# Moving the zero fills of a count table, and adding up its rows on VectorE, in a four-layer graph network

## The chip, the core and the metric

The kernel runs on one core of a Trainium2 chip. It is one program with five instruction streams: TensorE (PE), VectorE (DVE), ScalarE (ACT), GpSimd (POOL) and SyncE (SP, which here only issues DMAs). The metric is the device time of one execution in microseconds, and lower is better.

## The reference

There are 1250 nodes with 1024 features and 21250 edges, each with one of 8 types. Four layers follow each other, each as `x = layernorm(x + layer(x))`:

```python
# layer 0: graph convolution with symmetric degree normalisation, plus self loops
h = x @ W.T + b;  out = segment_sum(norm[:, None] * h[col], row)
# layer 1: two SAGE layers
h = relu(x @ W_self0 + mean(x[src] -> dst) @ W_neigh0 + b0)
out = h @ W_self1 + mean(h[src] -> dst) @ W_neigh1 + b1
# layer 2: graph attention with 4 heads on 256 features (down, attention, up)
e = einsum(leaky_relu(xl[src] + xr[dst]), att);  alpha = softmax of e over each dst
out = segment_sum(alpha * xl[src]) @ W_up
# layer 3: relational convolution and a gate
u = x @ root + bias
for r in range(8):
    mask = (edge_type == r)
    sums = segment_sum(x[src] * mask, dst)
    cnt = segment_sum(mask, dst)
    u = u + (sums / maximum(cnt, 1)) @ weight[r]
z = concat(u, x) @ w_gate + b_gate
out = tanh(u) * z + x * (1 - z)
```

## The kernel before, in words

The kernel turns the graph into dense matrices of edge counts, so that each aggregation is a matmul. Two kinds of tables are built in DRAM. `T0` is three copies of a 1280 x 1250 table of all edges, which are added together later. `TR` is one table of 10240 x 1250 floats (51.2 MB), a block of 1250 rows for each of the 8 edge types: row = source node, column = target node.

A table is first filled with zeros by DMAs that SyncE issues. Then GpSimd adds the edges to it with `add_counts`: 167 indirect DMAs, each of which adds 128 values to 128 addresses (repeated edges are summed beforehand by `equal_keys` on TensorE and VectorE, which also writes the addresses `adr`). An add into TR waits until the one before has landed. The adds into T0 go round three tables, so each waits for the one three before it.

GpSimd's queue holds, in this order: the 167 adds into T0; the 167 adds into TR (L1670 for both); for the attention layer 167 x 2 gathers of rows of XL and XR (L1707, tiles gl and gr), which wait for `xl_out`, the landing of all rows of XL and XR; and between them, eight tiles behind, 167 scatters of the edges' logits into EM (L1697), which wait for `ee`. After these come products for the softmax.

SyncE's queue holds, in this order: the fills of T0; the loads of x and W of layer 0 (`paced`); the 80 fills of TR (`zero_w` to 128 rows each, tied to the adds into T0 by `t0_add[ORDER[t]](t)`); the 30 loads of slabs of T0, which become the matrix `bp`; the stores of `bp` to BD; the loads of x (`load_x`, L1823), of which the later ones wait for the turn of an earlier row block (`xT`) and its store to X1; then, in the first SAGE layer, the loads of weights (`load_weights`, L1844), and from its second quarter on the fills of EM, 2.56 MB each. A SAGE layer has 4 quarters of 256 output columns. In each, TensorE computes ten tiles `hn` (24 matmuls each, with the neighbour weights, wb0) and then ten tiles `so` (24 with the self weights, wb1, and 20 with the matrix am).

In the attention layer VectorE works on batches of five gathered tiles (four instructions, the last a `tensor_reduce` to `ee`), and after each of the first 16 batches runs `beside(b)`, which waits for round b of TensorE's and ScalarE's precomputation for the last layer (`wa`, `xw`, `wat`; tile wb_t) and prepares the weights of round b + 2. The softmax's maxima (`mx`, L1043) are reduces over `eb[:, :, h]`, in which the four heads lie next to each other.

The relational layer runs over 16 half-relations (`HALVES`): relation rel, and half h of the target columns (640, then 610). ScalarE copies the ten blocks of TR's counts of a half-relation to `a16[n % 2]` in float16. Then TensorE makes, for each of 8 feature blocks f, the product `agg` of the node features (two float16 parts, xh and xo) with the ten blocks in two chunks of columns (384 and 256 or 226); after f = 0 it makes `cnt`, ones times the ten blocks, which gives the number of edges in each column on all partitions. Then, for o in range(8), it multiplies with the relation's weights in 24 matmuls per chunk (L582). VectorE evicts `agg` into `ml`, turns `cnt` into the reciprocals `ib`, scales and adds each chunk of the output (`tmp`, `acc`), and after each o subtracts the high part of weights two tiles ahead (`low3`, L1146). PSUM tiles are taken from eight banks in rotation.

Of the kernel before, what the change touches and what calls it, by code (L numbers as in the profile page):

```python
# [5 lines left out]
F32 = mybir.dt.float32  # L6
# [113 lines left out]
def program(nc, x, xt, src, dst, ety, w0, b0, ws0, wn0, bb0, ws1, wn1, bb1, rmsw, wdown, wl, wr, att, wup, wupt,  # L120
            wrel, root, bias, wgate, bgate, out):
    ctx = ExitStack()
    with ctx:
# [35 lines left out]
        tr_fill, em_fill = [landed(f"tr_fill{i}") for i in range(2)], landed("em_fill")  # L159
# [23 lines left out]
        zero_w = at("zero_w", [128, N], F32, 200.46875)  # L183
# [96 lines left out]
        tmp = [at(f"tmp{i}", [128, 384], F32, 8.5 + 1.5 * i) for i in range(3)]  # L280
        ib = at("ib", [128, 640], F32, O + 180.25)
        rsb = at("rsb", [128, N], F32, O + 182.75)
        gs = at("gs", [128, 2, 2, 640], F32R, O + 93)
        ws = [at(f"ws{i}", [128, 2, 2, 128], F32R, kb) for i, kb in enumerate((O + 103, 15.5, O + 168.25, 8.5, 10.5, 13))]
        ones_h = at("ones_h", [128, 128], F16, 16.75)
        graw = at("graw", [128, 2, 640], F32, O + 88)
# [20 lines left out]
        def tensor(pe):  # L307
# [278 lines left out]
            for n, (h, rel) in enumerate(HALVES):  # L586
                av = a16[n % 2]
                w.wait_ge(*A("a16", n, 9))
                for f in range(8):
# [5 lines left out]
                    if f == 0:  # L595

                        for c, (o0, cn) in enumerate(HC[h]):
                            ps = psum.take("cnt", n, c)
                            w.wait_ge(*V("ones_h"))
                            w.wait_ge(*psum.empty("cnt", n, c))  # L600
                            sum_of(ps[:, 0:cn], [(ones_h[0:ROWS[k], :], av[0:ROWS[k], k, o0:o0 + cn])
                                                 for k in range(NT)]).then_inc(*P.tick("cnt", n, c))
# [63 lines left out]
        def vector(dve):  # L666
# [71 lines left out]
            for k in range(NT):  # L738
# [7 lines left out]
                if k == 9:  # L746
                    for f in tr_fill:
                        w.wait_ge(*f("tr"))
# [347 lines left out]
            w.wait_ge(*wu_in("wu"))  # L1096

# [44 lines left out]
            w.wait_ge(*P("root", 15, 384))  # L1142

# [7 lines left out]
            dve.tensor_copy(ones_h[:, :], ones[:, :]).then_inc(*V.tick("ones_h"))  # L1151
# [6 lines left out]

            turn = [0]
            for n, (h, rel) in enumerate(HALVES):  # L1160
# [15 lines left out]
                for o in range(8):  # L1176
# [18 lines left out]
                    if n == 15 and o == 2:  # L1195
                        load_g(0)
            V.at["u",] = V.n
# [61 lines left out]
        def scalar(act):  # L1259
# [263 lines left out]
            def load_counts(n, k):  # L1523
# [3 lines left out]
                if n == 1:  # L1527
                    w.wait_ge(*P("root", 15, 384))
                    w.wait_ge(*V("gs", 1))
                elif n > 1:  # L1530
# [112 lines left out]
        def gpsimd(pool):  # L1643
# [15 lines left out]
            pool.memset(zero_w[:, :], 0.0).then_inc(*G.tick("zero_w"))  # L1659
# [14 lines left out]
            for t, n in enumerate(ORDER):  # L1674
# [7 lines left out]
                add_counts(T0[n], 0, t, TPAD * N - 1).then_inc(*t0_add[n].tick(t))  # L1682
            for s in t0_add:
                s.at["last",] = s.n
            for f in tr_fill:
                w.wait_ge(*f("tr"))
# [83 lines left out]
        def sync(sp):  # L1770
            w = Waits(sp)

            def fill(table, value, r0, r1):
                u = value.shape[1]
# [365 lines left out]
```

## Time and profile before

| what | value |
|---|---|
| median of three runs | 4223.73 us (4222.12 to 4232.81) |
| the profiled execution | 4222.12 us |
| its span, first to last instruction | 4220.4 us |
| TensorE busy | 3403.1 us (81%) |
| VectorE busy | 1729.3 us (41%) |
| GpSimd busy | 1209.3 us (29%) |
| ScalarE busy | 817.6 us (19%) |
| moved by DMA | 453.36 MB, 107 GB/s over the span |
| chain that ended last | TensorE 71%, GpSimd 8%, DMA 7%, issue 5% |

Busy shares are means over stages that have different limits. The table says which engine has the most work; which one sets the end has to be read stage by stage.

### The profile page before, as it was taken

The numbers are of one execution on the slowest core, as the hardware profiler recorded it, in microseconds if no ns is written. First come the engines' busy times: TensorE is split into PE (matmuls) and PEld (weight loads), VectorE is DVE, ScalarE is ACT, GpSimd is POOL, SyncE is SP. The second block draws the span as 40 slices with busy tenths as digits, with TensorE's granted clock in tenths as the row PEclk, the third lists the DMA queues.
The fourth block names the chain that finished last, engine by engine and source line by source line (L and its number), as shares of the span: only waits on it lengthen the run. The fifth ranks groups of instructions, "written<-read, shape, count | busy, mean of one in ns | idle before, by whom it ended". The sixth has DMA issues, their size and how long they took to land.

```text
span 4220.4 us, 55150 instructions
## 1 busy us (share of the span) xinstructions
PE 3403.1 (81%) x23302; PEld 3023.2 (72%) x23302; DVE 1729.3 (41%) x3831; ACT 817.6 (19%) x1239; POOL 1209.3 (29%) x948
## 2 busy tenths in 40 slices
PE   5790499999997687800049799999999999999987
PEld 5450379999996576700048588888888888888887
DVE  8650642224234332333258633333333333333366
ACT  0000131112012111100058322222222222222124
POOL 2678333223320555577755200000000000000021
PEclk8895699999998787855579899999999999999999
DMA  8687735564223333222246422222222222222132
GB/s 203 145 224 204 269 82 117 134 130 109 48 75 100 124 115 99 90 74 66 66 172 225 135 70 71 70 71 70 71 73 70 82 76 77 78 76 70 52 120 94
DMA packets 245125, 453.36 MB, mean 107 GB/s; under 512 B 82108, under 2 KB 150451, under 8 KB 243371
## 3 DMA queue, kind: packets, MB, share of 16 engines
q1 hardware_dynamic: 140534, 360.51, 26.0%
q0 software_dynamic: 74080, 52.74, 7.9%
q10 hardware_dynamic: 30262, 36.59, 2.5%
q8 instruction: 182, 2.98, 0.3%
q14 instruction: 67, 0.54, 0.0%
HBM read 303.99 MB, written 145.74 MB: 107 GB/s over the span
## 4 chain that ended last, share of the span: by engine, by line
PE 71%; POOL 8%; DMA 7%; issue 5%; ACT 4%; DVE 3%; SPq 1%; another core or an unknown queue 1%; POOLq 0%; ACTq 0%; DVEq 0%
PE ps L313 43%; PE ps L582 24%; PE ps L379 2%; POOL EM L1697 2%; POOL gr L1707 2%; ACT pb L1486 2%; POOL gl L1707 2%; POOL T L1670 2%; DMA T<-cnt,adr 2%; DMA T<-zero 2%; PE ps L318 1%; DMA slab<-T 1%; ACT pt L1503 1%; DMA xin<-in_x_t 1%; DMA ar<-TR 1%
## 5 line engine op out<-in xcount | busy, mean ns | idle before, releaser
L582 PE MATMUL ps<-mh,whl 128*128 128x384 f32 (+2 forms) x4608 | 999.2, 308 | 20.7 <-DVE gs L1156 14.4
L582 PEld LDWEIGHTS ps<-mh,whl 128*128 128x128 f32 x4608 | 774.7, 190 | 21.2 <-issue 14.5
L582 PE MATMUL ps<-ml,whl 128*128 128x384 f32 (+2 forms) x2304 | 707.5, 307 | 0.0
L313 PE MATMUL ps<-a,xh 128*128 128x384 f16 (+5 forms) x2560 | 682.3, 296 | 0.0
L313 PE MATMUL ps<-a,xo 128*128 128x384 f16 (+5 forms) x2560 | 679.6, 296 | 0.0
L313 PE MATMUL ps<-wb,xth 128*128 128x256 f32 (+1 forms) x2560 | 460.7, 282 | 7.2 <-DVE xtl L860 5.2
L1745 POOL TENSOR_TENSOR graw<-graw,rsb 128x1280 f32<-128x1280 f32 (+1 forms) x2 | 5.9, 2928 | 1571.6 <-DMA graw<-GD 1571.6
L582 PEld LDWEIGHTS ps<-ml,whl 128*128 128x128 f32 x2304 | 437.9, 190 | 0.0
L1670 POOL DMA_INDIRECT TR<-cnt,adr x167 | 274.6, 1644 | 533.5 <-DMA TR<-cnt,adr 495.1
L313 PEld LDWEIGHTS ps<-wb,xth 128*128 128x128 f32 (+1 forms) x2560 | 389.2, 186 | 8.3 <-DVE xtl L860 5.4
L313 PE MATMUL ps<-wb,xtl 128*128 128x256 f32 (+1 forms) x1280 | 358.6, 280 | 0.0
L318 PE MATMUL ps<-ident,pb 128*128 128x128 f32 (+3 forms) x400 | 51.5, 278 | 368.4 <-POOL pb L1722 368.4
L1184 DVE TENSOR_TENSOR tmp<-ps,ib 128x384 f32<-128x384 f32 (+2 forms) x256 | 123.7, 483 | 502.7 <-PE ps L582 502.7
L1166 DVE TENSOR_TENSOR ml<-ps,mh 128x384 fp32r<-128x384 f32 (+2 forms) x256 | 122.6, 479 | 481.0 <-ACT mh L1267 481.0
L313 PEld LDWEIGHTS ps<-a,xo 128*128 128x128 f16 (+1 forms) x2560 | 250.4, 98 | 90.8
L313 PEld LDWEIGHTS ps<-a,xh 128*128 128x128 f16 (+1 forms) x2560 | 249.1, 97 | 91.7
L318 PEld LDWEIGHTS ps<-ident,pb 128*128 128x128 f32 (+3 forms) x400 | 45.4, 148 | 369.3 <-POOL pb L1722 369.3
L1670 POOL DMA_INDIRECT T<-cnt,adr x167 | 260.4, 1559 | 139.9 <-DMA T<-cnt,adr 74.8
L1267 ACT ACTIVATE whl<-wraw 128x1024 fp32r<-128x1024 f32 x160 | 169.3, 1060 | 633.9 <-PE ps L582 622.7
L313 PE MATMUL ps<-xth,whl 128*128 128x416 f32 (+1 forms) x768 | 232.1, 374 | 42.0 <-issue 41.9
L1267 ACT ACTIVATE mh<-ps 128x384 fp32r<-128x384 f32 (+2 forms) x256 | 110.3, 431 | 733.5 <-PE ps L313 733.5
L313 PEld LDWEIGHTS ps<-wb,xtl 128*128 128x128 f32 (+1 forms) x1280 | 239.6, 187 | 0.0
(243 smaller groups left out, 5448.3 us busy)
## 6 DMA issues: line engine op xcount, KB each, us to landing
wraw<-in_L_gnn_weight SPq DMA_DIRECT2D x128, 512.0 KB, 3.5
TR<-zero_w SPq DMA_DIRECT2D x80, 625.0 KB
EM<-neg SPq DMA_DIRECT2D x10, 2500.0 KB
ar<-TR SPq DMA_DIRECT2D x72, 320.0 KB
eb<-EM SPq DMA_DIRECT2D x9, 2500.0 KB, 9.6
ar<-TR SPq DMA_DIRECT2D x72, 305.0 KB
slab<-T SPq DMA_DIRECT2D x27, 625.0 KB, 5.4
T<-zero SPq DMA_DIRECT2D x20, 625.0 KB
```

Source lines behind the costliest of these rows:

```text
L313: i = pe.matmul(ap, l, r, start=(q == 0), stop=(q == len(pairs) - 1))
L318: ins = pe.transpose(o, i, q)
L379: ins = pe.matmul(ps[0:r, :], bp[0:ROWS[k], k, 128 * i:128 * i + r], y[0:ROWS[k], k, 512 * j:512 * j + 512], start=(k == 0 and q == 0), st ...
L582: ins = pe.matmul(ps[:, 0:cn], l, r, start=(q == 0), stop=(q == len(pairs) - 1))
L1166: dve.tensor_tensor(ml[:, f, o0:o0 + cn], psum.at("agg", n, f, c)[:, 0:cn], mh[:, f, o0:o0 + cn].bitcast(F32), ALU.subtract).then_inc(*t)
L1184: dve.tensor_tensor(tmp[q][:, 0:cn], psum.at("wm", n, o, c)[:, 0:cn], ib[:, o0:o0 + cn], ALU.mult).then_inc(*psum.taken_out(V, "wm", n, o, c))
L1267: return act.activation(o, i, ACT.Copy).then_inc(*A.tick(*key))
L1486: act.activation(pb[n][0:r, :], eb[a][0:r, :, h], ACT.Exp, bias=mx[0:r, a, h:h + 1]).then_inc(*A.tick("exp", i, h))
L1503: act.activation(pt[n][:, :, 0:r], four(psum.at("pt", i, h, k0), r), ACT.Copy).then_inc(*t)
L1670: return pool.indirect_dma_start(out=flat, out_offset=bass.IndirectOffsetOnAxis(ap=adr[:, n, t:t + 1], axis=0), in_=cnt[:, n, t:t + 1], in ...
L1697: pool.indirect_dma_start(out=diag, out_offset=bass.IndirectOffsetOnAxis(ap=adr[:, 0, t:t + 1], axis=0), in_=ee[:, t, :], in_offset=None, ...
L1707: pool.indirect_dma_start(out=to[a][:, m, :], out_offset=None, in_=table, in_offset=bass.IndirectOffsetOnAxis(ap=ei[:, row, t:t + 1], axis ...
```

## The change

Three things change together.

The zeros of TR are written elsewhere in SyncE's queue, and in other pieces. The 80 fills of 128 rows from the 1250-wide tile `zero_w` go, with their waits. In their place `zero_counts(c)` writes 640 rows from the 250-wide tile `zero`, 16 times: c = 0 to 6 between the loads of x, c = 7 to 15 in the first quarter of the first SAGE layer. GpSimd still waits for all fills before its first add into TR. VectorE's wait for the fills at k == 9 goes, as `bp` no longer shares memory with `zero_w`.

The ten blocks of a half-relation's counts are added up on VectorE before TensorE sees them. `total_counts(n)` waits for the last block of `a16`, reduces over the ten blocks into `asum`, copies it to float16 (`ash`) and keeps the rest in `asl`. It runs once before the loop and then within half-relation n, after o == 6, for n + 1. TensorE's `cnt` is ones times `ash` plus ones times `asl`: 4 matmuls for each half-relation in place of 20.

Because the reduce reads all 128 partitions of the last block, which has 98 rows, that block is set to zero once in either buffer (`pad`), and ScalarE's first copies into each buffer wait for that.

```diff
@@ tensor
                     if f == 0:
                         for c, (o0, cn) in enumerate(HC[h]):
                             ps = psum.take("cnt", n, c)
-                            w.wait_ge(*V("ones_h"))
+                            w.wait_ge(*V("as", n))
                             w.wait_ge(*psum.empty("cnt", n, c))
-                            sum_of(ps[:, 0:cn], [(ones_h[0:ROWS[k], :], av[0:ROWS[k], k, o0:o0 + cn])
-                                                 for k in range(NT)]).then_inc(*P.tick("cnt", n, c))
+                            sum_of(ps[:, 0:cn], [(ones_h[:, :], ash[:, o0:o0 + cn]),
+                                                 (ones_l[:, :], asl[:, o0:o0 + cn])]).then_inc(*P.tick("cnt", n, c))
@@ vector
-                if k == 9:
-                    for f in tr_fill:
-                        w.wait_ge(*f("tr"))
...
+            dve.memset(a16[0][:, 9, :], 0.0).then_inc(*V.tick("pad", 0))
...
             w.wait_ge(*P("root", 15, 384))
+            w.wait_ge(*gd_out("gd"))
+            dve.memset(a16[1][:, 9, :], 0.0).then_inc(*V.tick("pad", 1))
...
             low3(0)
             low3(1)
-            dve.tensor_copy(ones_h[:, :], ones[:, :]).then_inc(*V.tick("ones_h"))
+            dve.tensor_copy(ones_h[:, :], ones[:, :]).then_inc(*V.tick())
+            w.wait_ge(*V.now())
+            dve.tensor_copy(ones_l[:, :], ones[:, :]).then_inc(*V.tick())
+
+            def total_counts(n):
+                u = HW[HALVES[n][0]]
+                w.wait_ge(*A("a16", n, 9))
+                w.wait_ge(*V.now())
+                dve.tensor_reduce(out=asum[:, 0:u], in_=a16[n % 2][:, :, 0:u].rearrange("p k d -> p d k"), axis=AX.X,
+                                  op=ALU.add).then_inc(*V.tick())
+                w.wait_ge(*V.now())
+                dve.tensor_copy(ash[:, 0:u], asum[:, 0:u]).then_inc(*V.tick())
+                w.wait_ge(*V.now())
+                dve.tensor_tensor(asl[:, 0:u], asum[:, 0:u], ash[:, 0:u], ALU.subtract).then_inc(*V.tick("as", n))
...
+            total_counts(0)
             turn = [0]
             for n, (h, rel) in enumerate(HALVES):
...
                     low3(s + 2)
                     if n == 15 and o == 2:
                         load_g(0)
+                    if n < 15 and o == 6:
+                        total_counts(n + 1)
@@ gpsimd
-            pool.memset(zero_w[:, :], 0.0).then_inc(*G.tick("zero_w"))
...
-            for f in tr_fill:
-                w.wait_ge(*f("tr"))
+            w.wait_ge(*tr_fill("tr"))
             for t in range(ET):
                 w.wait_ge(*tr_add.now())
@@ sync
-            w.wait_ge(*G("zero_w"))
-            for c in range(80):
-                f, t = tr_fill[c % 2], 40 + 3 * c // 2
-                w.wait_ge(*f.now())
-                w.wait_ge(*t0_add[ORDER[t]](t))
-                fill(TR, zero_w, 128 * c, 128 * c + 128).then_inc(*f.tick("tr"))
...
+            def zero_counts(c):
+                fill(TR, zero, 640 * c, 640 * c + 640).then_inc(*tr_fill.tick("tr"))
+
             for i in range(NX):
                 load_x(i)
             for i in range(NT):
@@
                     load_x(i + 3)
+                if i < 7:
+                    zero_counts(i)
@@
             load_weights(0, 1, 0)
             for q in range(4):
                 for i in range(NT):
+                    if q == 0 and i < 9:
+                        zero_counts(7 + i)
                     if q > 0 and i in (1, 4, 7):
```

## Rows read from the trace of the kernel before

**Rows 1.** Stages of the span: busy us of each engine (instructions), clock, DMA share, GB/s.

```profile
418.00:480.00 62.00, 12.65 (x27) 7.49 (x27) 34.23 (x43) 0.00 (x0) 20.76 (x11) 0.50 0.89 296
...
1367.00:1785.00 418.00, 312.37 (x1500) 275.46 (x1501) 131.50 (x128) 53.16 (x92) 248.88 (x243) 0.82 0.35 108
1785.00:2150.00 365.00, 16.50 (x86) 16.05 (x85) 110.57 (x78) 2.32 (x5) 264.92 (x258) 0.52 0.23 64
...
2412.00:4020.00 1608.00, 1607.85 (x11539) 1414.20 (x11540) 598.53 (x959) 336.76 (x533) 3.10 (x1) 1.00 0.22 73
```

**Rows 2.** Chain of waits from 1760 to 2175 us, by line.

```profile
by line: issue 24.2%; POOL EM L1697 22.9%; POOL gr L1707 20.1%; POOL gl L1707 17.6%; another core or an unknown queue 5.6%; DMA nb<-BD 3.7%; DMA EM<-ee,adr 1.5%; ACT pb L1486 1.2%; POOL pb L1722 0.7%; PE ps L318 0.5%; ACT xw_t L1464 0.4%; D
```

**Rows 3.** Timeline of GpSimd: start, us, instruction, idle before it and what ended it.

```profile
418.27 1.56 POOL L1670 DMA_INDIRECT TR<-cnt,adr  x1 [0.30 <-issue]
...
1224.53 1.56 POOL L1670 DMA_INDIRECT TR<-cnt,adr  x1 [2.28 <-DMA TR<-cnt,adr]
1366.95 1.02 POOL L1707 DMA_INDIRECT gl<-XL,ei  x1 [140.87 <-DMA XR<-xrn]
```

**Rows 4.** GpSimd's idle time at L1670 from 230 to 418 us: us, times.

```profile
  DMA T<-cnt,adr: 11.2, 21
```

**Rows 5.** DMA from 47 to 98 us, in the fills of T0.

```profile
DMA packets 13265, 11.63 MB, mean 228 GB/s; under 512 B 1728, under 2 KB 13248, under 8 KB 13261
```

**Rows 6.** Timeline of SyncE's DMA issues.

```profile
491.28 72.39 SPq L1823 DMA_DIRECT2D zt<-in_x  x10
...
647.30 1.46 SPq L1844 DMA_DIRECT2D wp<-in_L_gnn_W_neigh  x2
673.76 1.46 SPq L1844 DMA_DIRECT2D wp<-in_L_gnn_W_self  x2
...
836.05 32.51 SPq L1776 DMA_DIRECT2D EM<-neg  x4
```

**Rows 7.** Timeline of VectorE: the first use of x's last row block.

```profile
588.34 0.75 DVE L815 SCALAR_TENSOR_TENSOR zt<-ps,dis,zt 98x512 f32<-98x512 f32 x1 [2.27 <-PE ps L379]
```

**Rows 8.** Chain of waits in order of time, in the first SAGE layer: start, us, what.

```profile
648.47 293.54 PE ps L313 x2480
```

**Rows 9.** Two stretches of the adds into TR (busy us and count), one add of GpSimd's timeline.

```profile
675.00:880.00 205.00, 52.36 (x33) 1.00 0.73 164
900.00:1200.00 300.00, 110.84 (x70) 0.98 0.32 74
...
1084.36 1.56 POOL L1670 DMA_INDIRECT TR<-cnt,adr  x1 [2.24 <-DMA TR<-cnt,adr]
```

**Rows 10.** Timeline of VectorE: the first split of wb_t.

```profile
1426.64 0.42 DVE L1010 TENSOR_TENSOR wb_t<-ps,wb_t 128x256 fp32r<-128x256 f32 x1 [18.21 <-issue]
```

**Rows 11.** Chain of waits in order of time, in the relational layer.

```profile
2511.12 44.15 PE ps L313 x340
...
2610.10 46.26 PE ps L313 x340
2656.36 56.29 PE ps L582 x384
```

**Rows 12.** Reduces, grouped by line and shape: count, busy us, mean ns, idle before.

```profile
L1043 DVE TENSOR_REDUCE mx<-eb 128x1 f32<-128x1250 f32 x36 | 88.0, 2451 | 29.9 <-DMA eb<-EM 29.9
...
L1030 DVE TENSOR_REDUCE ee<-gl 128x20 f32<-128x1280 f32 x33 | 49.0, 1486 | 1.1
...
L986 DVE TENSOR_REDUCE ed<-zg 128x4 f32<-128x256 f32 x9 | 3.8, 420 | 0.3
```

**Rows 13.** Timeline of VectorE about the start of half-relation 2.

```profile
2604.08 1.22 DVE L1146 TENSOR_TENSOR whl<-wraw,whl 128x1024 fp32r<-128x1024 f32 x1
...
2617.22 0.56 DVE L1172 TENSOR_SCALAR ib<-ps 128x384 f32<-128x384 f32 x1 [0.79 <-PE ps L313]
```

**Rows 14.** TensorE's waits from 2370 to 2440 us: total, times, longest.

```profile
PE ps L313 <- DVE ones_h L1151: 9.2, 1, 9.2
```

More of the change, by code:

```diff
@@ L158, in program @@
         paced = [landed(f"paced{i}") for i in range(2)]
-        tr_fill, em_fill = [landed(f"tr_fill{i}") for i in range(2)], landed("em_fill")
+        tr_fill, em_fill = landed("tr_fill"), landed("em_fill")
         t0_add, tr_add = [landed(f"t0_add{i}") for i in range(3)], landed("tr_add")
@@ L182, in program @@
         neg = at("neg", [128, 250], F32, 2)
-        zero_w = at("zero_w", [128, N], F32, 200.46875)
         bc = at("bc", [128, D], F32, 3)
@@ L280, in program @@
         tmp = [at(f"tmp{i}", [128, 384], F32, 8.5 + 1.5 * i) for i in range(3)]
+        asum = at("asum", [128, 640], F32, 13)
         ib = at("ib", [128, 640], F32, O + 180.25)
@@ L284, in program @@
         ws = [at(f"ws{i}", [128, 2, 2, 128], F32R, kb) for i, kb in enumerate((O + 103, 15.5, O + 168.25, 8.5, 10.5, 13))]
+        ash = at("ash", [128, 640], F16, 15.5)
+        asl = at("asl", [128, 640], F32R, 13)
         ones_h = at("ones_h", [128, 128], F16, 16.75)
+        ones_l = at("ones_l", [128, 128], F32R, 17)
         graw = at("graw", [128, 2, 640], F32, O + 88)
@@ L1526, in load_counts @@
                 w.wait_ge(*tr_in[q](NT * n + k))
[L1527 to L1530, printed above, removed]
+                if n < 2:
+                    w.wait_ge(*V("pad", n))
+                else:
                     w.wait_ge(*P("agg", n - 2, 7, 1))
@@ L1681, in gpsimd @@
                 w.wait_ge(*V("adr", 0, min(t // 17 * 17 + 16, ET - 1)))
-                add_counts(T0[n], 0, t, TPAD * N - 1).then_inc(*t0_add[n].tick(t))
-            for s in t0_add:
-                s.at["last",] = s.n
-            for f in tr_fill:
-                w.wait_ge(*f("tr"))
+                add_counts(T0[n], 0, t, TPAD * N - 1).then_inc(*t0_add[n].tick("last"))
+            w.wait_ge(*tr_fill("tr"))
             for t in range(ET):
@@ L1773, in fill @@
             def fill(table, value, r0, r1):
-                u = value.shape[1]
-                n = (r1 - r0) // 128 * (table.shape[1] // u)
-                return sp.dma_start(table[r0:r1, :].rearrange("(p a) (b f) -> p (a b) f", p=128, f=u),
-                                    value[:, None, :].broadcast_to([128, n, u]), allow_slow_non_contiguous=False)
+                n = (r1 - r0) // 128 * (table.shape[1] // 250)
+                return sp.dma_start(table[r0:r1, :].rearrange("(p a) (b f) -> p (a b) f", p=128, f=250),
+                                    value[:, None, :].broadcast_to([128, n, 250]), allow_slow_non_contiguous=False)
             def bias_rows(v):
@@ L1889, in x1_for @@
                         w.wait_ge(*em_fill("em"))
+                        w.wait_ge(*tr_fill("tr"))
                         for b in range(5):
```

## The prediction

> **What bounds the kernel now.** I first cut the span into stages, to see which engine is full in which [rows 1]. From 2412 to 4020 us TensorE is busy 1608 of 1608 us: this is the relational layer's loop over 16 half-relations, and each column of matmul taken out of it counts. From 1785 to 2150 it is busy 16.5 of 365 us, GpSimd 265 of 365. The chain of waits says what sets the time there: GpSimd's gathers (gl, gr) and scatters (EM) and the time between their issues [rows 2]. So the second thing to look for is whatever lies ahead of the gathers in GpSimd's queue, and that is the 167 scatter-adds into TR. GpSimd's timeline [rows 3] has them from 418.3 to 1226 us, then 140.9 us of idle time until the rows of XR have landed, and the first gather at 1367.0. This idle time is all the slack that the adds have.
>
> **Part 1: the zero fills of TR move behind the first adds.** Before, 80 fills ran beside the scatter-adds into T0. Now 16 fills of 3.2 MB (10240 x 1250 x 4 bytes in all, 51.2 MB) stand in SyncE's queue between loads, 7 between the loads of x and 9 in the first quarter of layer 0. The adds into TR can't start before the last has landed.
>
> What leaving brings: in the T0 adds from 230 to 418 us, 21 waits for a landing sum to 11.2 us, of which 0.3 us each is the usual step between two adds, so 4.9 us go [rows 4]. The slab loads that follow no longer share the transfer engines with TR adds; I put 3 us on that. Together 8 us earlier (bounds 0 and 15).
>
> What arriving costs hangs on the rate. While zeros were written in the same 1000-byte pieces, the core moved 228 GB/s in all [rows 5], so a fill takes 14.1 us. Four EM fills of 2.56 MB held SyncE 32.5 us at their issue [rows 6]: a full queue, in which a load waits for the fills ahead of it. I step through it:
> - Loads of x start at 491.3 [rows 6], now 483. With BD's rows ahead of them (6.25 MB) and x0 to x3 (2 MB) at about 285 GB/s (the slab stage moved 296, in longer pieces [rows 1]), the first fill lands near 515. Then each row block brings one load of x (0.52 MB, 2.3 us), one fill (14.1) and one store of X1 (2.3): 18.7 us against the 10.2 us that TensorE takes. x9 lands at 515 + 2.3 + 5 x 18.7 = 611. VectorE wanted it at 588.3 [rows 7]. That is 23 us late, and layer 0 starts 23 us late, near 640.
> - Fills 7 to 10 stand ahead of the two loads issued at 647.3, fills 11 to 15 ahead of those issued at 673.8 [rows 6]. Four fills end at 696 and their weights at 701, in time (quarter 1 would start near 721). Five more, and some 3 us of other stores, end at 775: the last fill. The weights of the self part follow at 780 and are split at 785. When they are wanted follows from the chain of layer 0 [rows 8]: 2480 matmuls in 293.5 us are 0.118 each, the first 240 of a quarter 28.4 us and the other 440 52.1. The first 240 of the layer ran to 648.5, 31.5 after 617.0; so 640 + 31.5 + 52.1 + 28.4 = 752, and TensorE stands 33 us. Layer 0 then ends 56 us later than before, and so would XR land: 1423 instead of 1367.
> - The adds start at 775. From 900 to 1200 us 70 of them took 300 us, 4.29 each; beside the EM fills, from 675 to 880, 33 took 205, which is 63 us more than at 4.29 [rows 9]. The EM fills now lie after 775, so inside the adds as before: 167 x 4.29 + 63 = 779. The quickest pace is 3.8 us (1.56 busy and 2.24 waiting, the third of rows 9), which gives 634 + 63 = 697; the pace of the whole run before, 808 us for 167, gives 808.
> - The adds end at 775 + 779 = 1554, later than XR (1423). The gathers start 187 us later than at 1367.
>
> What is given back: before, the first split of the XW weights (wb_t) came 60 us after the first gather [rows 10], as VectorE and TensorE had the wmean, wus and first XW round still ahead. After, these are done before the first gather, and that split comes some 22 us behind it. TensorE's 16 rounds, to which the first 16 batches are tied, so run 38 us ahead. I take 35 us as regained (bounds 0 and 60). Sum of part 1: +187 - 35 = +152 us.
>
> **Part 2: the counts are added up on VectorE.** For each half-relation TensorE multiplied ones with ten blocks in two chunks, 20 matmuls. Now it does 4. A pair of chunks costs 46.26/170 = 0.272 us (640 columns) or 44.15/170 = 0.260 (610), and in fp32r 56.29/192 = 0.293 [rows 11]. Ten pairs become one of each kind: 2.16 and 2.04 us less, in 16 half-relations 33.6 us. This lies on the full engine and counts whole, if the sums are ready.
>
> They come from one tensor_reduce over a16 with the summed index outermost in memory: neighbours in the order of reading stand 1280 bytes apart, 6400 elements a lane (6100 in the other half). The trace has two kinds of reduce [rows 12]: with elements side by side, 1280 take 1486 ns and 256 take 420, so 1.04 ns each and 153 ns fixed; with elements 16 bytes apart (mx), 1250 take 2451, so 1.84 each. Ours is like mx. 6400 x 1.84 + 153 = 11.9 us, 6100 give 11.4. At 1.04 they would be 6.8 and 6.5. The copy and the subtraction that follow, at 1.04 ns and 0.15 fixed, are 1.6 us, with handing over 1.7.
>
> The reduce stands in VectorE's queue after the whl subtraction of o = 6; ahead of half-relation 2 this starts at 2604.1 and ends at 2605.3. TensorE comes to its counts some 1.8 us (ten matmuls of 384 columns and the handing over) before their first eviction at 2617.2, at 2615.4 [rows 13]. The sums are ready at 2605.3 + 11.9 + 1.7 = 2618.9: TensorE waits 3.5 us. Where 6100 elements are summed I put 3.1. So 15 times 3.3 = 50 us. At 1.04 ns they would be ready at 2613.8, in time, and no wait is left. Behind the reduce VectorE's evictions of o = 7 and the first agg chunks queue up, some 5 us of work, and eight banks hold more than 10 us of matmuls, so no second wait. For the first half-relation nothing hides the sums: TensorE already waited for VectorE there, until ones_h, 9.2 us [rows 14], and now stands 11.9 + 1.7 + 0.2 = 14 us longer (8.7 at 1.04). The rest costs nothing: two memsets and the second ones of 0.2 us, the zero_w memset on GpSimd before the first fill had landed. Sum of part 2: -33.6 + 50 + 14 = +30 us.
>
> A rule bears on this size. The Trainium skill, "VectorE: DVE Perf Modes", section on the perf-mode tier table, has tensor_reduce in the 1x mode for every type, and by one element a cycle at 0.96 GHz 6400 elements would be 6.7 us; the sum by that is the -25 us of the first rival. The same skill's "SBUF — State Buffer" (Door 1) says that each access in a new 16-byte line pays a penalty, which is the side of the mx rows.
>
> **Sum.** The profiled execution took 4222.1 us (span 4220.4), 1.6 us below the median of 4223.7. 4222 + 152 + 30 = 4404; I say 4405.
>
> **Rivals.**
> - *The reduce runs at 1.04 ns.* Part 2 becomes -33.6 + 8.7 = -25, the time 4349. For it: both reduces are the same operation, and 16 bits an element is less to read than mx has. Against it: mx and the exponentials from the same 16-byte grid are both slow.
> - *The adds keep their quick pace.* 775 + 697 = 1472, gathers 105 us late, the time 4322. For it: with the layers shifted, the last third of the adds runs where little else is moved. Against it: 4.29 was the mean over a stretch with no fills.
> - *The queue is worse than I think.* Fills at 200 GB/s or held by SyncE's own issue end near 800, the adds take 808: gathers 241 us late, the time 4456. For it: SyncE was held in rows 6. Against it: 228 GB/s was measured beside adds.
> - *What was moved stays hidden, and the kernel is faster.* If the gathers still started on XR's landing and the layers didn't stand, 8 us at the start and part 2 at its better price would give 4222 - 8 - 25 = 4189. The point that decides is the last fill's landing: it must be at 1367 - 779 = 588 us, and nine fills are issued only behind layer 0's first loads, past 610.
>
> **How the numbers follow.** Forecast 0.50; quick reduce 0.15; quick adds 0.13; worse queue 0.14; hidden 0.04; and 0.04 for something in between that ends near the old time, half of it within 0.3%. The range reaches from below the quick adds (4322, less some of what is regained) to above the worse queue: 4290 to 4495. A change under 0.3% (13 us) can't be told from none here. Slower 0.94, same 0.02, faster 0.04.
>
> **What would show it.** TR adds begin near 775 and end near 1554, with no idle time of GpSimd before the first gather; TensorE stands some 33 us in quarter 1 of layer 0; VectorE's reduce has 11 to 12 us; a half-relation's wait for asl of about 3 us, and 14 in the first. Wrong would be: gathers that begin at XR's landing, or adds whose pace at the end is far from 4.3 us.

## The result and the profile after

| what | before | after |
|---|---|---|
| median of four runs each | 4224.90 us (4222.12 to 4232.81) | 4360.03 us (4358.53 to 4362.73) |
| the profiled execution | 4222.12 us | 4343.69 us |
| its span | 4220.4 us | 4341.9 us |

The changed kernel is slower: the ratio is 1.0318, with a 95% interval of 1.0300 to 1.0335. The forecast was 4405 us, with a range of 4290 to 4495. The ratio and its interval are worked out from the single runs, here and below, and can differ by 0.1% from the quotient of the two medians. The profiled execution of after lies 16 us below the median of its runs; where such a difference comes from is the subject of the last pair of experiments.

First the stages, from the windows of the changed kernel (columns as in [rows 1]: window and its length, then busy us and instructions of PE, PEld, DVE, ACT and POOL, the granted clock, the DMA share, GB/s).

```profile
470.00:620.00 150.00, 119.93 (x584) 96.55 (x582) 75.00 (x204) 51.63 (x95) 0.00 (x0) 0.89 1.00 273
620.00:980.00 360.00, 327.31 (x2720) 326.50 (x2720) 77.08 (x141) 50.44 (x100) 57.97 (x37) 0.95 0.85 188
...
1882.00:2248.00 366.00, 0.00 (x0) 0.00 (x0) 104.34 (x73) 0.00 (x0) 271.33 (x265) 0.50 0.22 63
2510.00:4141.00 1631.00, 1584.08 (x11281) 1390.95 (x11282) 791.32 (x1007) 336.75 (x533) 3.61 (x1) 0.99 0.21 72
```

The reader is to see three things. The transfers are full from 470 to 620 us and beyond, where the fills now are. The stage of the gathers and scatters (third line) has the same shape as before and lies 98 us later. And in the relational layer (last line) VectorE has 791 us of work where [rows 1] had 599, while TensorE, which was busy without a gap, now has some 47 us of idle time.

GpSimd's timeline answers to [rows 3] (start, us, instruction, and the idle time before it with what ended it).

```profile
753.40 1.56 POOL L1686 DMA_INDIRECT TR<-cnt,adr  x1 [344.80 <-DMA TR<-zero]
...
1532.44 1.56 POOL L1686 DMA_INDIRECT TR<-cnt,adr  x1 [2.25 <-DMA TR<-cnt,adr]
1534.30 1.03 POOL L1720 DMA_INDIRECT gl<-XL,ei  x1 [0.30 <-issue]
...
2245.76 0.97 POOL L1710 DMA_INDIRECT EM<-ee,adr  x1 [1.91 <-DMA EM<-ee,adr]
```

The adds begin at 753.4, when the last fill has landed, and the last one starts 779 us later. The 140.9 us of idle time before the first gather have shrunk to the step of 0.3 us: the gathers now follow the adds and no longer XR. They start at 1534.3 instead of 1367.0, 167.3 us later. The last scatter into EM starts at 2245.8 instead of 2147.3, 98.5 us later. So 68.8 us of the delay are regained in between.

SyncE's timeline over layer 0 answers to [rows 6].

```profile
617.60 1.46 SPq L1854 DMA_DIRECT2D wp<-in_L_gnn_W_self  x2
619.11 37.08 SPq L1788 DMA_DIRECT2D TR<-zero  x4
656.23 14.93 SPq L1854 DMA_DIRECT2D wp<-in_L_gnn_W_neigh  x2
671.20 61.15 SPq L1788 DMA_DIRECT2D TR<-zero  x5
732.40 12.80 SPq L1854 DMA_DIRECT2D wp<-in_L_gnn_W_self  x2
```

SyncE itself is held at the issues of the fills, 61.2 us for five. The first of the five took 0.6 us and the others 14.3 to 16.5 each (the last of them heads the chain below), about the time in which one fill is moved; I read that as a full queue. The self weights of quarter 1, issued at 673.8 before, are issued at 732.4. TensorE's waits from 560 to 1000 us (total, times, longest) show whom that hits.

```profile
PE ps L316 <- DVE hlo L924: 30.7, 1, 30.7
PE ps L321 <- ACT zt L1311: 17.7, 2, 14.8
```

The wait named by hlo ends at 758.2. The chain of waits tells what was behind it.

```profile
718.10 14.26 SPq L1788
732.40 12.23 SPq L1854
744.67 10.84 DMA wp<-in_L_gnn_W_self
755.54 1.06 ACT wb L1285
756.63 1.23 DVE wb L849
757.85 0.34 DVE hlo L924
758.24 220.71 PE ps L316 x1848
```

This is a fill's turn in the queue, then the load of the weights, then their two-part split. The hlo named by the wait had only the last third of a microsecond in it.

The reduces and what follows them, grouped by shape, answer to [rows 12] (count, busy us, mean ns of one, idle before).

```profile
L1161 DVE TENSOR_REDUCE asum<-a 128x640 f32<-128x6400 f16 x8 | 90.2, 11273 | 0.3
L1042 DVE TENSOR_REDUCE mx<-eb 128x1 f32<-128x1250 f32 x36 | 88.0, 2451 | 30.0 <-DMA eb<-EM 30.0
L1161 DVE TENSOR_REDUCE asum<-a 128x610 f32<-128x6100 f16 x8 | 86.7, 10832 | 0.3
...
L1166 DVE TENSOR_TENSOR asl<-asum,ash 128x640 fp32r<-128x640 f32 x8 | 6.6, 826 | 0.3
...
L1164 DVE CAST ash<-asum 128x640 f16<-128x640 f32 x8 | 3.9, 494 | 0.3
```

One half-relation's start in the chain of waits of the relational layer, where [rows 11] had matmuls alone:

```profile
2713.27 1.15 DVE whl L1148
2714.44 11.33 DVE asum L1161
...
2725.80 0.50 DVE ash L1164
...
2726.33 0.84 DVE asl L1166
...
2727.21 40.53 PE ps L316 x284
```

VectorE's reduce has become a link in the chain. TensorE's waits from 2480 to 4160 us sum up what it costs, against the 9.2 us of [rows 14].

```profile
PE ps L316 <- DVE asl L1166: 56.1, 16, 21.8
```

### The profile page after: what moved, and what is told of

It is laid out like the page before. It is cut to its first block, busy times and chain, and to the rows that moved or that the text cites. A ratio compares the mean times of both kernels' runs of the same rounds, so it can differ in the third digit from the quotient of the medians.

```text
span 4341.9 us, 54544 instructions
## 1 busy us (share of the span) xinstructions
PE 3352.6 (77%) x23046; PEld 3000.1 (69%) x23046; DVE 1920.7 (44%) x3882; ACT 813.8 (19%) x1239; POOL 1208.1 (28%) x947
## 4 chain that ended last, share of the span: by engine, by line
PE 55%; POOL 13%; DMA 11%; DVE 8%; issue 7%; ACT 3%; SPq 2%; POOLq 0%; ACTq 0%; DVEq 0%
PE ps L316 30%; PE ps L585 21%; DVE asum L1161 4%; POOL EM L1710 4%; POOL gr L1720 3%; POOL gl L1720 3%; POOL T L1686 3%; DMA TR<-cnt,adr 2%; DMA EM<-ee,adr 2%; DMA T<-zero 2%; PE ps L382 2%; ACT pb L1504 2%; SPq L1788 1%; PE ps L321 1%; DMA slab<-T 1%
## 5 line engine op out<-in xcount | busy, mean ns | idle before, releaser
L585 PEld LDWEIGHTS ps<-mh,whl 128*128 128x128 f32 x4608 | 774.9, 190 | 21.0 <-issue 14.5
L316 PE MATMUL ps<-wb,xth 128*128 128x256 f32 (+1 forms) x2560 | 463.7, 283 | 37.8 <-DVE hlo L924 30.7
L1021 DVE TENSOR_TENSOR gl<-gl,gr 128x1280 f32<-128x1280 f32 (+1 forms) x34 | 50.0, 1471 | 564.3 <-DMA gr<-XR,ei 564.3
```

The lines of the kernel that those rows point to most:

```text
L316: i = pe.matmul(ap, l, r, start=(q == 0), stop=(q == len(pairs) - 1))
L585: ins = pe.matmul(ps[:, 0:cn], l, r, start=(q == 0), stop=(q == len(pairs) - 1))
```

## The experiments

All times are medians. Each kernel is compared with the kernel before on the same chip: 4232.84 us beside `fills_only`, `counts_only`, `half_adds` and `side_by_side`, 4228.71 beside `gathers_later`, `running_sum`, `both_better` and `fills_by_gpsimd`, 4223.78 beside the last pair. "Stage" is the time from the start of the first gather to the start of the last scatter into EM, and "relational" that from the split of whl ahead of the first half-relation to the wait for WW at its end (before: 2397.91 to 4023.30, 1625.4 us; after: 2496.10 to 4144.55, 1648.5).

### The two parts alone

`fills_only` is the kernel before with the moved fills, the counts by 20 matmuls:

```diff
+                if i < 7:
+                    zero_counts(i)
...
+                    if q == 0 and i < 9:
+                        zero_counts(7 + i)
```

> The kernel before with the zero fills of TR moved as in the change, and the counts multiplied as before. Theory (late adds hold the gathers): the last scatter into EM comes some 98 us later than before, as in the changed kernel, and nothing of it comes back, so the time is that of the changed kernel less 23 us: about 4337 by the median, 4321 in the profiled execution. Rival (most of the loss comes from the counts on VectorE, or the two parts make each other worse): within 60 us of before.

Measured: 4345.24 us, ratio 1.0270 (1.0233 to 1.0306). The adds run from 749.6 to 1532, the first gather starts at 1532.4, the stage takes 739 us, the relational layer 1626.2. The time is near the expected one, but the last scatter comes 124 us later than before and not 98: the gathers start as in after, and the stage is 27 us longer than there.

`counts_only` has the fills where they were, and the sums on VectorE:

```diff
-                            sum_of(ps[:, 0:cn], [(ones_h[0:ROWS[k], :], av[0:ROWS[k], k, o0:o0 + cn])
-                                                 for k in range(NT)]).then_inc(*P.tick("cnt", n, c))
+                            sum_of(ps[:, 0:cn], [(ones_h[:, :], ash[:, o0:o0 + cn]),
+                                                 (ones_l[:, :], asl[:, o0:o0 + cn])]).then_inc(*P.tick("cnt", n, c))
```

> The changed kernel with the fills of TR where they were before, and only the counts added up on VectorE. Theory: TensorE is spared 34 us and waits 12.6 us for the first sums and 15 times 2.3 us for the others: 23 us... worked out from the two profiles, +13 if the first wait alone is added to the balance of the others, +23 by the ends of the relational stage; I expect 4238 to 4248. Rival (the saving on TensorE is real once the fills are out of the way): under 4215.

Measured: 4266.85 us, ratio 1.0073 (1.0042 to 1.0104). The first gather starts at 1364.7 on XR's landing; the relational layer takes 1647.4 us, with the same 56.1 us of waits for asl. The time lies above the expected 4238 to 4248. Here the stage took 797 us against 780 before; the change doesn't touch it, and the last experiments return to that.

So both parts make the kernel slower by themselves. The moved fills are the larger one, and the relational layer is longer by 22 us in one kernel and unchanged in the other.

### Are the adds on the path to the end?

`half_adds` is the changed kernel with 83 of the 167 adds into TR; the counts of the other edges are left out.

```diff
-            for t in range(ET):
+            for t in range(83):
                 w.wait_ge(*tr_add.now())
```

> The changed kernel with only 83 of the 167 scatter-adds into TR, so the counts of the last layer are incomplete; all else is the same. Theory: the adds end near 1172 us, the gathers start when XR has landed, near 1405, 37 us later than before, and take as long as before, so the time is 37 + 23 us over before: about 4285. Rival (the adds don't hold anything, the loss comes from the queue of loads and from elsewhere): no change against the changed kernel, 4360.

Measured: 4297.75 us, ratio 1.0142 (1.0101 to 1.0183). GpSimd's timeline:

```profile
1181.49 1.56 POOL L1686 DMA_INDIRECT TR<-cnt,adr  x1 [2.14 <-DMA TR<-cnt,adr]
1402.92 1.02 POOL L1720 DMA_INDIRECT gl<-XL,ei  x1 [219.88 <-DMA XR<-xrn]
```

With fewer adds the gathers fall back on XR's landing, now at 1402.9 in place of 1367.0. That is the delay that the late layer 0 would make alone, 36 us; the other 131 us of the first gather's delay are the adds'. But of these 131 us the stage gave much back: it took 811 us here and 711.5 in after. A later start of the gathers isn't lost whole. The expectation of 4285 us had the stage as long as before, and it was 31 us longer; the last experiments show what a stage can differ by between two executions.

### What gives the time back?

`gathers_later` is the kernel before with one more wait: the first gather waits for the first round of XW matmuls.

```diff
             w.wait_ge(*xl_out("last"))
+            w.wait_ge(*P("wat", 0))
```

> The kernel before with one wait more: GpSimd's first gather waits until TensorE has finished the first of the 16 XW rounds. In the changed kernel the stage from the first gather to the last scatter took 69 us less than before. Theory (what shortens it is that TensorE is a round ahead of the gathered batches, so its pauses are covered): the gathers start some 60 us later than before, the stage takes 715 to 745 us instead of 780, GpSimd's waits for ee shrink from 100 us to under 35, and the time is within 20 us of before, possibly below. Rival (the lead has no part in it, the stage takes what it takes): 60 us slower than before.

Measured: 4232.30 us against 4228.71, ratio 1.0016 (0.9986 to 1.0046). The first gather starts at 1425.1, 58 us later than before, and yet the last scatter starts at 2149.0 against 2147.3. GpSimd's waits from 1300 to 2150 us:

```profile
POOL EM L1697 <- DMA EM<-ee,adr: 33.1, 15, 3.0
POOL EM L1697 <- DVE ee L1030: 14.8, 1, 14.8
```

In the kernel before the same two waits are 13.4 and 100.8 us. So a delay of the gathers by some 60 us cost nothing that these runs can tell (by the interval, from 6 us gained to 19 lost): it replaces waits for `ee`, which come because the first 16 batches are tied to TensorE's rounds.

### Why is the reduce slow, and does its time set TensorE's wait?

`side_by_side` has the same number of elements and instructions, but adds ten adjacent columns of a block in place of the same column of ten blocks; the counts are therefore sums of other elements.

```diff
-                dve.tensor_reduce(out=asum[:, 0:u], in_=a16[n % 2][:, :, 0:u].rearrange("p k d -> p d k"), axis=AX.X,
+                dve.tensor_reduce(out=asum[:, 0:u].rearrange("p (k g) -> p k g", k=10),
+                                  in_=a16[n % 2][:, :, 0:u].rearrange("p k (g t) -> p k g t", t=10), axis=AX.X,
```

> The changed kernel with a reduce of the same number of elements into the same number of sums, but over ten elements that lie side by side in memory; so it adds up ten neighbouring columns of one block instead of one column of ten blocks, and the counts are others. Theory (the distance in memory sets the reduce's time): the reduce takes about 6.8 us instead of 11.3, TensorE waits only in the first half-relation, and the time is some 39 us below the changed kernel, about 4321. Rival (float16 input or the short inner loop of ten sets it): the reduce stays at 11 us and the time at 4360.

Measured: 4327.90 us, ratio 1.0229 (1.0197 to 1.0261). Its reduces, and TensorE's wait in the whole relational layer:

```profile
L1161 DVE TENSOR_REDUCE asum<-a 128x640 f32<-128x6400 f16 x8 | 54.6, 6820 | 0.3
L1161 DVE TENSOR_REDUCE asum<-a 128x610 f32<-128x6100 f16 x8 | 52.1, 6507 | 0.3
```

```profile
PE ps L316 <- DVE asl L1167: 17.7, 1, 17.7
```

The order in which the elements are read is the only difference between 11273 and 6820 ns. With it goes each wait but the first, and the relational layer takes 1601.2 us, 24.2 less than before; the first rival of the prediction had -25. The whole time is 7 us above the expected 4321, as the stage was again longer than in after (738 us).

### A sum that is quick with this layout

`running_sum` is `counts_only` with nine fp16 additions of whole rows in place of reduce, copy and subtraction, and one matmul for each chunk in place of two. The sums of counts are small whole numbers, which float16 holds exactly.

```diff
-                dve.tensor_reduce(out=asum[:, 0:u], in_=a16[n % 2][:, :, 0:u].rearrange("p k d -> p d k"), axis=AX.X,
-                                  op=ALU.add).then_inc(*V.tick())
...
+                for k in range(1, NT):
+                    w.wait_ge(*V.now())
+                    dve.tensor_tensor(ash[:, 0:u], (av[:, 0, 0:u] if k == 1 else ash[:, 0:u]), av[:, k, 0:u], ALU.add).then_inc(
+                        *(V.tick("as", n) if k == NT - 1 else V.tick()))
```

> The fills as before, and the ten blocks added up on VectorE by nine float16 additions into one tile of 640 columns instead of one reduce; no low part, so TensorE's counts are 2 matmuls (the counts are small integers, which float16 holds exactly). Theory (the reduce over distant elements was the price, adding on VectorE is not): an addition takes 0.5 to 0.8 us, nine take 4.5 to 7.4, TensorE waits only in the first half-relation for 5 to 8 us and is spared 38, so about 32 us faster than before. Rival (any work of VectorE at this place delays TensorE): slower than before by 10 us or more.

Measured: 4199.97 us against 4228.71, ratio 0.9931 (0.9907 to 0.9954): 0.7% faster than the kernel before. The additions and TensorE's wait:

```profile
L1162 DVE TENSOR_TENSOR ash<-ash,a 128x640 f16<-128x640 f16 x64 | 31.5, 492 | 2.2
```

```profile
PE ps L314 <- DVE ash L1162: 14.0, 1, 14.0
```

Nine additions are 4.4 us, ready well before TensorE asks for them, and the relational layer takes 1591.6 us, 33.8 less than before. Part 2 of the change is a gain, then, if the sum is made this way.

`both_better` adds the wait of `gathers_later` to it.

> The two edits before it together: float16 additions for the counts, and the gathers one XW round later. If both theories hold, the effects add: 32 us faster by the counts, and the gathers' part as measured alone beside it. Rival: the parts disturb each other and the sum is missed by over 15 us.

Measured: 4201.55 us, ratio 0.9944 (0.9918 to 0.9970), not told apart from `running_sum`. That fits the expectation, as `gathers_later` alone could not be told from before.

### Is it SyncE's queue, or the bandwidth?

`fills_by_gpsimd` is the changed kernel with all 16 fills issued by GpSimd after `bp`, where nothing stands behind them but the adds.

```diff
+            w.wait_ge(*V("bp", 9))
+            for c in range(16):
+                table = TR[640 * c:640 * c + 640, :].rearrange("(p a) (b f) -> p (a b) f", p=128, f=250)
+                pool.dma_start(table, zero[:, None, :].broadcast_to([128, 25, 250])).then_inc(*tr_fill.tick("tr"))
             w.wait_ge(*tr_fill("tr"))
```

> The changed kernel with the 16 fills of TR issued by GpSimd in one go as soon as the last block of bp is done (GpSimd is idle there), instead of by SyncE between its loads. Theory (loads stand behind fills in SyncE's queue): TensorE's wait of 31 us in layer 0 goes, layer 0 ends within 15 us of before, the last fill lands near 710 us instead of 750, and the adds and the gathers are 35 to 50 us earlier; time about 4315. Rival (it is the transfer engines' bandwidth that holds the loads, whatever the queue): the loads are as late as in the changed kernel, and TensorE stands as long.

Measured: 4377.44 us, ratio 1.0352 (1.0312 to 1.0392). The expectation missed: it had the last fill land early, a time of 4315 us, and layer 0 end within 15 us of before (it starts 21 us later and ends 21.5 us later). GpSimd's timeline:

```profile
474.10 7.77 POOL L1702 DMA_DIRECT2D TR<-zero  x5 [61.60 <-DVE dgp L757]
575.76 7.61 POOL L1702 DMA_DIRECT2D TR<-zero  x5 [93.89 <-issue]
660.21 7.61 POOL L1702 DMA_DIRECT2D TR<-zero  x5 [76.85 <-issue]
751.61 1.50 POOL L1702 DMA_DIRECT2D TR<-zero  x1 [83.78 <-issue]
778.24 1.70 POOL L1686 DMA_INDIRECT TR<-cnt,adr  x1 [25.13 <-DMA TR<-zero]
```

It got five fills out at a time and then stood 77 to 94 us, and the adds began at 778.2, later than at 753.4. TensorE's wait of 30.7 us in quarter 1 is gone (the longest in layer 0 is 11.0, ahead of its first matmul), and the self weights of quarter 1 are issued at 695.3 in place of 732.4. From 620 to 760 us the core moves 250 GB/s in both kernels, so it isn't that the transfers had more room. The wait in layer 0 is indeed the turn in SyncE's queue, behind which the loads no longer stand. But the last fill didn't land earlier for it. Here GpSimd's own standing at the issues has a part in that, so how early the fills could land is not shown by this run.

### The same kernels once more

In all these profiles the stage differed by more than its cause would explain. What went with it were pauses of TensorE between its matmuls while gathers run, for which the trace names no releaser ("issue"): 76.6 us in the kernel before, none in after. To see whether they belong to the program or to the execution, `after_again` and `before_again` repeat the two kernels with nothing changed.

> The changed kernel once more, nothing altered, for a second profile of it. In its first profile TensorE had no pause of the kind issue while the gathers ran, and the 711.5 us from the first gather to the last EM scatter were the shortest of all profiles; the profiled execution (4343.7 us) was 15 to 19 us below the timed ones. Theory A (the pauses belong to the execution, not to the program): this profile has some, between 20 and 80 us in all between 1510 and 1990 us, the stage takes 720 to 755 us, and the profiled execution 4350 to 4385 us. Theory B (the pauses belong to the program, to where its instructions lie or what runs beside them): again none, 711 us and 4344 us. Under both the relational stage takes 1648.5 us from the whl split to the wait for WW, with 56.1 us of waits for asl, and the first gather is at 1534 (within 3).

> The kernel before once more, nothing altered, for a second profile. Its first had 76.6 us of such pauses of TensorE, 100.8 us of GpSimd's waits for ee and 780.3 us from the first gather to the last EM scatter. Theory A: pauses differ by more than 10 us from 76.6 and the stage moves the same way by 5 us or more. Theory B: 76 us and 780 us again, within 3. Under both the relational stage takes 1625.4 us.

Measured: `after_again` 4387.73 us (4376.51 to 4390.66), ratio 1.0385 (1.0343 to 1.0427); `before_again` 4244.26 us in its one execution. TensorE's waits in the stage, first of `after_again`, then of `before_again`:

```profile
PE ps L321 <- ACT whl L1285: 91.4, 1, 91.4
PE ps L316 <- issue: 39.9, 36, 3.5
```

```profile
PE ps L313 <- issue: 81.6, 120, 1.7
...
PE ps L318 <- issue: 1.9, 2, 1.7
```

The stages changed with nothing altered, by 17 us in the changed kernel and by 19.5 in the kernel before. The changed kernel had 39.9 us of pauses where its first profile had none, as theory A has it. The kernel before had 83.5 against 76.6: more than theory B allows, and less than the 10 us that theory A asked for, so here the pauses alone don't account for the stage. Neither the pauses nor the stage is fixed by the program. Whether it is the execution or the chip that makes the difference, one profile of each doesn't tell. The granted clock moves along: over the 16 rounds it was 0.88 in after (1560 to 1880 us) and 0.82 in `after_again` (1590 to 1930), 0.84 in before and 0.81 in `before_again` (1440 to 1800 in both). One expectation common to both theories failed: the adds of `after_again` began at 774.9 and not at 753.4, the first gather came at 1562.2, and TensorE's wait in quarter 1 of layer 0 was 39.7 us and not 30.7. The five fills held SyncE 62.6 us (61.2 in after) and layer 0's loads were issued 13 us later. So the stretch in which the transfers are full has a spread of its own, of some 20 us, and here it went on into the start of the gathers.

Two things follow for the runs above. The changed kernel has a ratio of 1.0318 (1.0300 to 1.0335) in one series of runs and 1.0385 in another, and the intervals don't overlap: an interval holds within its series, and a difference of under 0.7% between kernels of different series isn't shown by the times. And `fills_by_gpsimd`, beside the second profile of the changed kernel, is not late: its adds begin at 778.2 against 774.9, and its ratio of 1.0352 isn't told apart from 1.0385. The relational layer has no such spread: 1647.4 us in `after_again` (1648.5), 1626.0 in `before_again` (1625.4).

All profiles side by side. "Lead" is the time from the first gather to the first split of wb_t, which is small where TensorE's rounds are ready when the gathers start. A single wait of TensorE ahead of the first wa_t (6.8 us in `both_better`, 83.7 in `fills_only`) is left out of the pauses, as other profiles put it down to the split of whl on ScalarE.

| kernel | lead, us | pauses of TensorE, us | waits for ee, us | stage, us |
|---|---|---|---|---|
| after | 20.1 | 0 | 0 | 711.5 |
| gathers_later | 20.2 | 42.4 | 14.8 | 723.9 |
| after_again | 20.1 | 39.9 | 17.8 | 728.5 |
| side_by_side | 20.2 | 40.9 | 29.6 | 738 |
| fills_only | 20.2 | 50.1 | 25.1 | 739 |
| fills_by_gpsimd | 20.2 | 63.3 | 53.4 | 746 |
| both_better | 20.3 | 92.3 | 41.6 | 756 |
| running_sum | 59.2 | 65.9 | 63.8 | 763 |
| before | 59.7 | 76.6 | 100.8 | 780.3 |
| counts_only | 54.9 | 83.9 | 116.6 | 797 |
| before_again | 58.9 | 83.5 | 125.5 | 799.8 |
| half_adds | 54.9 | 96.4 | 133.3 | 811 |

In each of the two groups (a lead of 20 us, and one of 55 to 60) the stage grows by and large with the pauses. From the first group (711.5 at 0, 756 at 92.3: 0.48 us for each) a stage with a small lead and 76.6 us of pauses would take some 748 us, 32 us less than before's 780.3. That is an estimate; the other five points of the group lie within 10 us of such a line. That the two go together doesn't show which makes the other. What makes TensorE pause is not settled by any run here.

## Why the prediction was right in its course, and where its sizes were off

The direction and the places were right: the fills make the adds late, the adds make the gathers late, and the reduce makes TensorE wait in each half-relation. The size was not: the forecast of 182 us is half as much again as the 121.6 that lie between the two profiled executions. The terms, with the sum made against these executions:

| term | forecast, us | measured, us |
|---|---|---|
| first stage | -8 | -11 (the matmuls that follow `bp` start at 477.9, before 489.0) |
| layer 0 starts | 640 | 619.99 (before 617.04) |
| TensorE's stall in quarter 1 | 33 | 30.7 |
| end of layer 0 later by | 56 | 37 (lt<-HD at 980.4, before 943.4) |
| last fill landed, adds begin | 775 | 753.4 |
| adds last | 779 | 781 |
| first gather later by | 187 | 167.3 |
| regained in the stage | 35 | 68.8 |
| **part 1** | **+152** | **+98.5** |
| matmuls of the counts | -33.6 | -33.2 (read in `side_by_side`, below) |
| waits for asl, 15 | +50 | +34.3 |
| first half-relation | +14 | +12.6 |
| taking up again after the waits | none | +2.6 |
| TensorE's clock after the waits | none | +7.1 |
| **part 2** | **+30** | **+23.1** |

The five terms of part 2 make 23.4; the total of 23.1 is the difference of the two relational stages (1648.5 less 1625.4). 98.5 and 23.1 make the 121.6. Against the second profile of the changed kernel, which took 4390.5 us, the forecast of 4405 looks nearly exact, but the terms don't bear that out: there too the stage gave back 52 us and not 35.

*What was regained* is the term that was most off. The step said that TensorE's rounds run 38 us ahead, and took 35 as regained. The lead itself was 39.6 us (59.7 less 20.1). But all 100.8 us of waits for `ee` went, of which 30 came back as longer waits for landed scatters (43.8 us against 13.4). The 16 rounds ran quicker as well: the splits of wb_t span 327.4 us in after and 377.2 before. The step counted only the start of the rounds and took their pace as given. By the estimate above the lead was worth about 32 us, and the rest came with an execution in which TensorE didn't pause. `after_again`, with 39.9 us of pauses, regained 52 us (780.3 less 728.5).

*The last fill*: the step-through had row blocks of x at 18.7 us and x9 23 us late. In the trace x9 landed at 595.1, 7 us after 588.3 of [rows 7], and layer 0 began 3 us late. The fills moved at about the rate that I took: between those of the second batch the chain has 14.3 to 15.0 us a piece, against 14.1 from [rows 5]. But from 470 to 620 us the core moved 273 GB/s in all, and the loads of x beside the fills cost less than their share at 228. The repeated run, with the adds at 774.9, shows that this term isn't fixed to better than 20 us.

*The adds' pace* was right, 781 us against 779: from 753 to 900 us, beside the EM fills, 21 adds took 7.0 us each, from 900 to 1200 there were 66 at 4.5, and after that 79 at 4.2, nearer to the 4.29 of the forecast than to the quick rival's 3.8.

```profile
753.00:900.00 147.00, 33.08 (x21) 0.97 0.81 185
900.00:1200.00 300.00, 104.44 (x66) 0.98 0.39 86
1200.00:1532.00 332.00, 127.16 (x79) 0.83 0.30 68
```

*The reduce* was put with the mx rows and belongs there: (11273 - 153)/6400 is 1.74 ns an element, where mx has 1.84. With neighbours in memory, `side_by_side` shows (6820 - 153)/6400 = 1.04, the ee row's price. A rule of the Trainium skill speaks of this size: "VectorE: DVE Perf Modes", in its section on the perf-mode tier table, has the 1x mode for this instruction, and by one element a cycle at that page's 0.96 GHz 6400 elements are 6.7 us, an estimate. With the layout of `side_by_side` the trace agrees (6.82 us), with that of the change it doesn't (11.27 us), and there the measurement decides. The Trainium skill's "SBUF — State Buffer" (Door 1) says that an access which crosses to a new 16-byte line pays a penalty. Both strided rows agree with it in kind: 1.84 ns at a distance of 16 bytes and 1.74 at 1280, against 1.04 for neighbours.

*The wait of a half-relation* was 2.5 us where 640 columns are summed and 2.1 where 610 are, against 3.5 and 3.1: the reduce is 0.6 us shorter than forecast, and copy and subtraction 0.3 us.

*The matmuls taken out* brought what was forecast where nothing waits: in `side_by_side` a half-relation of 610 columns has 324 matmuls in 42.13 us, where [rows 11] has 340 in 44.15, 2.02 us less against a forecast of 2.04, and one of 640 columns has 44.13 where [rows 11] has 46.26, 2.13 less against 2.16. In after, the 284 matmuls behind a wait take 38.85 us (640 columns, the clock up) or 37.09 (610); with the 40 of the first agg ahead of the wait (5.44 and 5.20 us, at the price of [rows 11]) that is 1.97 and 1.86 us less than before. So each wait costs 0.16 us more than itself, 2.6 us in all, a term that the sum didn't have.

*The clock* was not in the sum; it is told below.

Of the rivals, the quick reduce and the quick adds are refuted by the rows above. The worse queue is not as bad, though `after_again` went part of its way (by its own terms that rival's time is 4222 + 241 - 35 + 30 = 4458, not 4456). The hidden one needed the last fill at 588 us; it came at 753.

## What to carry to other kernels

Before moving transfers, find what waits for the last of them and what stands behind them in the same queue: here one wait for the last fill put 781 us of serial adds behind layer 0's loads, past a slack of 141 us. A delay ahead of a stage that is paced by two engines isn't lost whole, so ask what the other engine has done by then, and take an interval for it from several profiles of one kernel. And a reduce on VectorE over a strided axis should be costed by a strided row of the trace; adding whole rows in float16, which holds these small counts exactly, did the same work in 4.4 us instead of 11.3.

## What was not expected of the hardware

**TensorE's clock fell after every second wait of 2.5 us.** In after, the first half-relation apart, TensorE idles 2.5 us ahead of each half-relation with 640 columns, and 2.1 us ahead of each with 610. After four of the seven former the granted clock is down for some 4 us, and after none of the latter. The windows of the changed kernel behind the first four waits with 640 columns that follow the first half-relation's (window, length, PE busy, clock, DMA share, GB/s):

```profile
2727.00:2732.00 5.00, 4.79 (x20) 0.66 0.09 25
...
2931.00:2936.00 5.00, 4.83 (x33) 1.00 0.07 13
...
3133.00:3138.00 5.00, 4.54 (x19) 0.68 0.09 10
...
3337.00:3342.00 5.00, 4.55 (x31) 1.00 0.04 7
```

From 2728 to 2732 the granted clock is 0.58, most of it at the lower level of 1.2 GHz. The 284 matmuls that follow take 40.53 us instead of 38.85, in four half-relations 6.7 us. The first half-relation has such a loss in both kernels: 2.24 us in after (41.09 less 38.85), 1.9 before (300 matmuls in 42.71 us, where 300 at the price of [rows 11] are 40.8). That is 0.4 more, 7.1 us in all. So a short wait of TensorE cost up to 1.7 us more than itself. `side_by_side` and `running_sum`, which have no such waits, come out within 1 us of their sums without this term. The loss comes by turns: in after behind the first, third, fifth and seventh of these waits, in `counts_only` and `after_again` behind the second, fourth and sixth. The latter two have 1647.4 us for the relational layer where after has 1648.5. In `half_adds` and `fills_by_gpsimd` it came behind the third, fifth and seventh, and behind one wait of 2.1 us ahead of 610 columns (38.8 us instead of 37.09). Why one wait brings it and the next doesn't is open.

**Fills issued by GpSimd** stop after five of 3.2 MB for 77 to 94 us, while SyncE got nine of them out between 619 and 732 us, with two loads among them, held for up to 16.5 us at an issue.

**TensorE's pauses** beside the gathers, up to 3.5 us each and from 0 to 96 us in all, differ between profiles of one kernel (0 and 39.9, 76.6 and 83.5), and a stage that GpSimd paces was longer where they were more.
